# Attention scores of four heads in one run, each head over its own 32 rows of the matmul array

### Which function is being tuned?

```python
logits_s = jnp.einsum('bhid,bhjd->bhij', q_s, k_s) * d ** (-0.5)
dot = jnp.einsum('bhipk,bhjpk->bhij', q_p, k_p)
qsq = jnp.sum(q_p * q_p, axis=(-1, -2))
ksq = jnp.sum(k_p * k_p, axis=(-1, -2))
pdist2 = qsq[..., :, None] + ksq[..., None, :] - 2.0 * dot
logits = logits_s - pdist2 * pscale[None, :, None, None]
attn = jax.nn.softmax(logits, axis=-1)          # b=64, h=8, l=193
out_s = jnp.einsum('bhij,bhjd->bhid', attn, v_s)
...
```

### What was edited?

The k copy keeps its four heads side by side in 128 rows. A score matmul takes 32 rows of q and k, at the head's own partitions, and the loop over heads is innermost, so that four matmuls in a row have four different groups of rows and write four different banks. All four heads' scores are issued at once, after the weighted values of the run before, and all four heads' shifted scores at once, after both halves of `q_shifted`. The maxima, the exponentials and the weighted values stay in two halves; in the weighted values the loops over heads and key tiles change places.

```diff
@@ -567,10 +567,10 @@
         sq = sb("squares", [128, 2, COLS])
         q_2 = [sb(f"q{n}", [128, 2, COLS]) for n in range(2)]
 
-        k_2 = [sb(f"k{n}", [128, HEADS, COLS]) for n in range(2)]
+        k_2 = [sb(f"k{n}", [128, 2, COLS]) for n in range(2)]
         vx2 = [sb(f"v_ext{n}", [ROWS, TILES, HEADS, 32]) for n in range(2)]
         mx = sb("maxima", [ROWS, 2, 2, 2]); mp = sb("max_placed", [ROWS, 2, 2, 64])
-        q2 = [sb(f"q_shifted{e}", [128, HALF]) for e in range(2)]
+        q2 = sb("q_shifted", [128, HALF])
         pt = sb("probs", [ROWS, 4, 2 * HALF])
         osb2 = [sb(f"heads_sb{n}", [128, 2, COLS]) for n in range(2)]
         rsum = sb("recip_sums", [ROWS, TILES, HEADS]); on = sb("heads_norm", [ROWS, TILES, HEADS, HD])
@@ -643,14 +643,12 @@
             nc.gpsimd.memset(oh[:, :, :], 0.0).then_inc(preset, 1)
             for n in range(2):
                 nc.gpsimd.memset(vx2[n][:, :, :, :], 0.0).then_inc(preset, 1)
-                nc.gpsimd.memset(k_2[n][:, :, :], 0.0).then_inc(preset, 1)
-                nc.gpsimd.memset(q2[n][:, :], 0.0).then_inc(preset, 1)
             nc.gpsimd.memset(mp[:, :, :, :], 0.0).then_inc(preset, 1)
             nc.gpsimd.memset(nhalf[:, :], -0.5).then_inc(preset, 1)
-            pool.wait_ge(preset, 9)
+            pool.wait_ge(preset, 5)
             for n in range(2):
                 nc.gpsimd.memset(vx2[n][:, :, :, HD:HD + 1], 1.0).then_inc(preset, 1)
-            pool.wait_ge(preset, 11)
+            pool.wait_ge(preset, 7)
 
             def patches(f):
                 pool.wait_ge(h_mm, f)
@@ -705,7 +703,7 @@
         @block.tensor
         def _(pe):
             T = nc.tensor
-            pe.wait_ge(preset, 11)
+            pe.wait_ge(preset, 7)
 
 
             def embed(f):
@@ -748,14 +746,16 @@
                 last.then_inc(v_mm, 1)
 
 
-            def scores(r, u, hh, q_, k_):
+            def scores(r, u, q_, k_):
                 b, g = u // 2, u % 2
                 for qt in range(2):
                     c = HALF * b + ROWS * qt
-                    last = T.matmul(at[0:ROWS, hh, HALF * qt:HALF * qt + SEQ], lhsT=q_[:, g, c:c + ROWS],
-                                    rhs=k_[:, 4 * g + hh, HALF * b:HALF * b + SEQ], start=True, stop=True)
-                if hh % 2 == 1:
-                    last.then_inc(s_mm, 1)
+                    for hh in range(4):
+                        head = slice(32 * hh, 32 * hh + 32)
+                        x = T.matmul(at[0:ROWS, hh, HALF * qt:HALF * qt + SEQ], lhsT=q_[head, g, c:c + ROWS],
+                                     rhs=k_[head, g, HALF * b:HALF * b + SEQ], start=True, stop=True)
+                        if qt == 1 and hh % 2 == 1:
+                            x.then_inc(s_mm, 1)
 
             def maxima(r, u, e):
                 if e == 0:
@@ -766,22 +766,24 @@
                                     rhs=ident[0:ROWS, 0:ROWS], start=True, stop=True)
                 last.then_inc(mT_mm, 1)
 
-            def shifted_scores(r, u, e, k_):
+            def shifted_scores(r, u, k_):
                 b, g = u // 2, u % 2
-                pe.wait_ge(q2_ready, 8 * r + (2 * u + e + 1))
-                for hh in (2 * e, 2 * e + 1):
-                    for kt in range(2):
-                        c = HALF * b + ROWS * kt
-                        last = T.matmul(at[0:ROWS, hh, HALF * kt:HALF * kt + HALF],
-                                        lhsT=k_[:, 4 * g + hh, c:c + ROWS], rhs=q2[e][:, :], start=True, stop=True)
-                last.then_inc(st_mm, 1)
+                pe.wait_ge(q2_ready, 8 * r + (2 * u + 2))
+                for kt in range(2):
+                    c = HALF * b + ROWS * kt
+                    for hh in range(4):
+                        head = slice(32 * hh, 32 * hh + 32)
+                        x = T.matmul(at[0:ROWS, hh, HALF * kt:HALF * kt + HALF],
+                                     lhsT=k_[head, g, c:c + ROWS], rhs=q2[head, :], start=True, stop=True)
+                        if kt == 1 and hh % 2 == 1:
+                            x.then_inc(st_mm, 1)
 
             def weighted_values(r, u, e, vx):
                 b, g = u // 2, u % 2
                 pe.wait_ge(exp_ready, 8 * r + (2 * u + e + 1))
-                for hh in (2 * e, 2 * e + 1):
-                    for kt in range(2):
-                        n = ROWS - kt
+                for kt in range(2):
+                    n = ROWS - kt
+                    for hh in (2 * e, 2 * e + 1):
                         last = T.matmul(xb[32 * hh:32 * hh + 32, 0:HALF],
                                         lhsT=vx[0:n, 2 * b + kt, 4 * g + hh, :],
                                         rhs=pt[0:n, hh, HALF * kt:HALF * kt + HALF],
@@ -866,10 +868,9 @@
                 for u in range(4):
                     if u < 2:
                         pe.wait_ge(qk_ready, 4 * r + (2 * u + 2))
-                    scores(r, u, 0, q_, k_)
-                    scores(r, u, 1, q_, k_)
                     if u > 0:
                         weighted_values(r, u - 1, 1, vx)
+                    scores(r, u, q_, k_)
                     if u == 0:
                         add_squares(r, 2)
                     if u == 1 and front:
@@ -884,16 +885,13 @@
                         if routing:
                             pe.wait_ge(slot_ready, s + 1)
                         attention_out(q)
-                    scores(r, u, 2, q_, k_)
                     maxima(r, u, 0)
-                    scores(r, u, 3, q_, k_)
                     if u == 0:
                         project(r, 3)
                     if u == 0 and routing:
                         normed2(s, xf2[p])
                     if u == 3 and front:
                         project(f, 1)
-                    shifted_scores(r, u, 0, k_)
                     maxima(r, u, 1)
                     if u == 0 and routing:
                         router(s)
@@ -908,7 +906,7 @@
                         if back:
                             pe.wait_ge(oT_ready, q + 1)
                         values(f)
-                    shifted_scores(r, u, 1, k_)
+                    shifted_scores(r, u, k_)
                     if u == 0 and routing:
                         gate_up(s)
                     if u == 0 and front:
@@ -957,7 +955,7 @@
         @block.scalar
         def _(act):
             A = nc.scalar
-            act.wait_ge(preset, 11)
+            act.wait_ge(preset, 7)
 
             def conv(f):
                 act.wait_ge(emb_mm, f + 1)
@@ -986,10 +984,7 @@
                     x = A.activation(q_[:, n, :], pb[:, 2, 0:COLS], ACT.Identity, bias=m.biasq[:, n:n + 1],
                                      scale=m.scaleq[:, n:n + 1])
                 else:
-                    for hh in range(4):
-                        rows = slice(32 * hh, 32 * hh + 32)
-                        x = A.activation(k_[rows, 4 * (n - 2) + hh, :], pb[rows, 2, 0:COLS], ACT.Identity,
-                                         bias=m.biask[rows, n - 2:n - 1])
+                    x = A.activation(k_[:, n - 2, :], pb[:, 2, 0:COLS], ACT.Identity, bias=m.biask[:, n - 2:n - 1])
                 x.then_inc(qk_ready, 1)
 
             def values(f, vx):
@@ -1141,7 +1136,7 @@
                 b, g = u // 2, u % 2
                 k = slice(64 * e, 64 * e + 64)
                 dve.wait_ge(mT_mm, 8 * r + (2 * u + e + 1))
-                V.tensor_tensor(q2[e][k, :], q_[k, g, HALF * b:HALF * b + HALF], xb[k, 256:256 + HALF],
+                V.tensor_tensor(q2[k, :], q_[k, g, HALF * b:HALF * b + HALF], xb[k, 256:256 + HALF],
                                 ALU.add).then_inc(q2_ready, 1)
 
 
@@ -1283,7 +1278,7 @@
                 slots(step, s)
                 weights(step, s)
 
-            dve.wait_ge(preset, 11)
+            dve.wait_ge(preset, 7)
             step = Steps(dve, own_f, STEPS_F)
             one_hot(step, 1)
             text(step, 1)
```

### What does the profiler show before the change?

One profiled execution on the slowest core, in us unless ns is written; L12 is line 12 of the kernel. 1 busy time (PEld: TensorE's weight loads), 2 busy tenths in 40 slices (PEclk: granted clock), 3 DMA queues, 4 the chain that ended last, 5 costly groups with the idle time before them and its releaser, 6 DMA issues. The chain is left out here.

```text
span 4810.4 us, 52970 instructions
## 1 busy us (share of the span) xinstructions
PE 2830.9 (59%) x15034; PEld 1929.8 (40%) x15035; DVE 2160.5 (45%) x6422; ACT 1079.6 (22%) x2380; POOL 2424.5 (50%) x1285
## 2 busy tenths in 40 slices
PE   4979999999999999674323332333334999300000
PEld 3857666676767777452112121121112555200000
DVE  3035565555656665433555555555533444211111
ACT  0034333333334333141111011101101444100000
POOL 0012333334333433506888888888852000488887
PEclk9989999999999999786555555555556999755555
DMA  4600000000000000052111111111101111111111
GB/s 179 260 5 9 11 11 9 9 8 10 8 6 6 7 5 4 4 174 50 20 21 20 21 20 20 21 20 21 20 14 34 57 58 59 37 31 32 31 31 30
DMA packets 357476, 167.60 MB, mean 35 GB/s; under 512 B 224567, under 2 KB 342793, under 8 KB 353980
## 3 DMA queue, kind: packets, MB, share of 16 engines
q0 software_dynamic: 229376, 51.48, 7.3%
q1 hardware_dynamic: 111420, 107.23, 6.8%
q10 hardware_dynamic: 16640, 8.39, 0.6%
HBM read 103.83 MB, written 62.62 MB: 35 GB/s over the span
## 5 line engine op out<-in xcount | busy, mean ns | idle before, releaser
L674 POOL DMA_INDIRECT scratch_buf<-xf,slot_i x256 | 553.6, 2162 | 146.0 <-issue 142.2
L1526 POOL DMA_INDIRECT scratch_buf<-s_xg,s_slot_i x256 | 563.0, 2199 | 109.8 <-issue 87.8
L1510 POOL DMA_INDIRECT s_gathered<-scratch_y,s_slots x256 | 555.5, 2170 | 99.5 <-issue 59.4
L2166 POOL DMA_INDIRECT o_gathered<-scratch_y,o_slots x256 | 551.9, 2156 | 97.9 <-issue 68.3
L668 POOL TENSOR_TENSOR rstd<-var_eps,nhalf 97x4 f32<-97x4 f32 x32 | 32.5, 1014 | 815.9 <-DVE var_eps L1163 815.9
L755 PE MATMUL scores<-k,q 128*97 128x193 f32 x2048 | 426.3, 342 | 0.0
L775 PE MATMUL scores<-q_shifted,k 128*97 128x194 f32 x2048 | 390.5, 334 | 33.5 <-DVE q_shifted L1144 32.4
L775 PEld LDWEIGHTS scores<-q_shifted,k 128*97 128x97 f32 x2048 | 329.0, 166 | 70.0 <-DVE q_shifted L1144 48.9
L1596 PE MATMUL s_tr_ps<-cst,s_xg 97*128 97x97 f32 x128 | 29.0, 381 | 554.7 <-DVE s_xg L1781 554.7
L755 PEld LDWEIGHTS scores<-k,q 128*97 128x97 f32 x2048 | 311.2, 165 | 70.5 <-issue 46.4
L1136 DVE TENSOR_REDUCE maxima<-scores 97x4 f32<-97x772 f32 x256 | 245.6, 959 | 172.3 <-PE scores L755 167.6
(11 more groups left out here) (379 smaller groups left out, 5940.2 us busy)
## 6 DMA issues: line engine op xcount, KB each, us to landing
patches<-in_xpat SPq DMA_DIRECT2D x16, 2432.0 KB, 8.8
t_rows<-scratch_buf SPq DMA_DIRECT2D x204, 64.0 KB, 1.7
scratch_y<-t_out SPq DMA_DIRECT2D x51, 256.0 KB, 2.3
scratch_buf<-zrow SPq DMA_DIRECT2D x8, 1024.0 KB, 27.3
x_rows<-scratch_buf SPq DMA_DIRECT2D x16, 512.0 KB, 4.3
scratch_y<-x_out ACTq DMA_DIRECT2D x16, 512.0 KB, 6.3
scratch_buf<-xf,slot_i POOLq DMA_INDIRECT x256, 5.2
x_w<-in_w SPq DMA_DIRECT2D x16, 256.0 KB, 6.2
```

The source lines that it names most:

```text
L674: nc.gpsimd.indirect_dma_start(out=d["buf1"], out_offset=bass.IndirectOffsetOnAxis(ap=sli[:, n:n + 1], axis=0), in_=xf[:, n % TILES, :], i ...
L1510: nc.gpsimd.indirect_dma_start(out=ga[:, n, :], out_offset=None, in_=d["y1"], in_offset=bass.IndirectOffsetOnAxis(ap=sl[:, n:n + 1], axis= ...
L1526: nc.gpsimd.indirect_dma_start(out=d["buf2"], out_offset=bass.IndirectOffsetOnAxis(ap=sli[:, n:n + 1], axis=0), in_=xg[:, n % TILES, :], i ...
L2166: nc.gpsimd.indirect_dma_start(out=ga[p][:, n, :], out_offset=None, in_=d["y2"], in_offset=bass.IndirectOffsetOnAxis(ap=sl[p][:, n:n + 1], ...
```

### What were the times without the change?

| what | value |
|---|---|
| time, median of 3 (lowest to highest) | 4816.35 us (4812.11 to 4819.75) |
| span of the profiled execution | 4810.4 us |
| TensorE busy in the whole span | 2830.9 us (59%) |
| TensorE busy from 300 to 1800 us, the steady part of the token stage | 1432.28 of 1500 us, granted clock 0.99 |
| maximum over the scores of two heads (VectorE, L1136) | 256 times, mean 959 ns |
| negated maximum placed (VectorE, L1137) | 317 ns mean from 300 to 1800 us, mostly 170 ns |
| transposed maxima of one half (TensorE, L765) | 0.55 us for its four instructions |
| q_shifted of one half (VectorE, L1144) | 256 times, mean 355 ns |
| exponential of one half (ScalarE, L1003) | 256 times, mean 817 ns |
| between the maxima of half 0 and its shift: hidden (L1176, L1178, second run), xf (L1169, first run) | two of 0.56 us; 2.41 us for its four |
| copy of k into four places (ScalarE, L991) | four of 0.58 us, against one of 0.67 us for q (L986) |
| memsets of k and q_shifted (GpSimd, L646 and L647) | twice 2.69 us and twice 0.26 us, once |
| shifted-score instructions from 300 to 1800 us (L775) | 1804, 64 to a pair: 28.1 pairs |

### Did it help?

Slower: a run takes 2.5% more time than it did.

The kernel became slower: 4936.9 us median (4926.1 to 4952.0, 4 runs) against 4816.6 us, a ratio of 1.0253 (95% interval 1.0233 to 1.0272). The profiled execution has a span of 4933.3 us. From the first exponential of the token stage to the last the kernel before took 1690.7 us (281.2 to 1971.9) and the changed kernel 1815.2 us (280.3 to 2095.5): the 124.5 us between them account for all of the 122.9 us between the two spans. A pair took 52.8 us on average before (1690.7 / 32) and 56.7 us after (1815.2 / 32).

A forecast was written before the change was run, and what follows sets the result against it. TensorE in order and GpSimd's row sending were about level; unstaggered, each run's chain would set 55 us a pair against 53.3. About 60 us over 32 pairs, less 6 for memsets, plus some 15 for the clock: 4885 us, range 4770 to 4985.

The forecast's parts named there:

- 15 us for the clock: TensorE in the token stage: short gaps may lower its granted clock, as to 0.90 after a 3 us wait; some 15 us added.
- 32 pairs at 55 us in place of 53.3: Token stage: 55 us a pair against a mean of 53.3, put at about 60 us more over 32 pairs.
- The chain without the stagger: Token stage: all heads' scores wait for both exponentials of the run before; some 10 us a run with nothing between.
- chains of 15, 11, 12.5 and 16.5 us: A pair's four runs: the chain plus VectorE's work between, output projection, values, router and projection; 55 us a pair.
- The pace of the new matmuls: Scores and shifted scores on TensorE: 1.0 to 1.5 us each group, some 2 to 3 us less a run.
- The other side: Token stage: groups nearer 0.5 us, fillers in the waits, GpSimd's loop alone binds at about 52 us; 4770 us; faster 0.25.
- The memsets: Zeroing for the k copies, dropped by the change: some 6 us less, once.

### Why was the prediction right on the direction, and for the wrong reason?

The prediction was 4885 us, slower, in a range of 4770 to 4985 us. The measured 4936.9 us lies in it, by luck: two of its terms were off in opposite ways. Without its 15 us for the clock it said 4870 us, 120 us above the 4750.5 us that were measured with the clock held up; and the clock was worth 186 us. The sum has a small slip besides: 32 pairs at 55 us in place of 53.3 give 54 us more, not 60.

**The main cause is TensorE's granted clock.** As a share of 2.4 GHz it fell from 0.99 to 0.77 between 300 and 1800 us, and the matmuls that the change leaves alone took 32.0 us a pair in place of 25.0, 1.28 times as long. Matmuls over 128 rows that compute nothing needed (idle matmuls), put into TensorE's waits in the changed kernel, raised the clock to 0.93, brought the unchanged matmuls to 27.4 us a pair and the time from 4936.9 to 4750.5 us, 1.4% under the kernel before. The prediction had this mechanism, but sized it at some 15 us, from the one dip to 0.90 after a wait in the kernel before; the idle matmuls won back 186 us. This is the step that failed most: a term taken from a kernel whose TensorE hardly ever waits, for a kernel that waits in every run. The wait for the maxima alone is, before and after, in the view of the waits between 300 and 1800 us (total, times, longest):

```profile
PE heads_out L765 <- DVE max_placed L1137: 18.7, 30, 1.4
...
PE heads_out L765 <- DVE max_placed L1132: 211.6, 176, 3.9
```

Nor did the clock always need a wait to fall. In the kernel before, TensorE had been busy for 17.96 of 18 us (942 to 960 us, at a clock of 1.00) when the clock went to 0.50, from 961 to 964 us, behind the output projection, which alternates matmuls over 128 rows and over one:

```profile
960.00:966.00 6.00, 6.00 (x25) 4.55 (x26) 1.48 (x3) 0.58 (x1) 0.00 (x0) 0.72 0.00 0
```

The Trainium skill, page "TensorE: Matmul & The Clock Gate", section "What's actually happening", says that the throttled state is the default and that activity releases it. The trace agrees in part: after a wait of 2.10 us for the maxima, in the second run, the shared expert's eight instructions took 1.88 us, against 1.11 us in the kernel before. But a high busy share did not bring the clock back: with the stagger put back and 32 rows a matmul, TensorE was busy for 43.31 of 44 us at a clock of 0.50, and that kernel took 5111.6 us. Against the kernel before, which has nearly the same order and the same busy time (1416 and 1432 of 1500 us, clocks of 0.67 and 0.99), this one has matmuls over 32 rows, two heads at a time, in place of 128, one k copy in place of four, and the changed loops of the weighted values. In the changed kernel idle matmuls over 32 rows gave back 92.9 us, over 128 rows 186.4 us. So both the matmuls over fewer rows and the waits go with the lower clock here; why the chip lowers it is not shown.

**The chain without the stagger was forecast to be the cost, and by itself it was not.** The prediction added up, for each of a pair's four runs, the steps that now follow one another: chains of 15, 11, 12.5 and 16.5 us, 55 us a pair. The changed kernel's pair took 17.2, 11.4, 14.1 and 13.5 us, 56.3 us, so the sum seemed right; but in a pair with the clock held up by idle matmuls the same order took 12.9, 12.8, 10.4 and 13.2 us, 49.3 us, less than the mean of 52.8 us before (the mean of that kernel is 50.9 us, (1908.0 - 278.1) / 32 by its first and last exponential). The first and third run, at clocks of 0.80 and 0.66 in the changed kernel, were some 4 us shorter each at 1.00. The fourth was overestimated by 3 us at either clock. A chain over long matmuls would have been another matter: without the stagger and with 128 rows a matmul the kernel took 5254.4 us.

**The pace of the new matmuls** was put at 1.0 to 1.5 us for a group of sixteen instructions, from the pace of the weighted values (eight in 0.48 us) or half of it, which would be 1.0 to 1.9 us. At the full clock the next instruction on TensorE starts 0.84 us after the group does (1.56 us at half), so the 1.4 us of the chains were nearly 0.6 us too long there, eight times a pair; by estimate that is 4.5 of the 5.7 us between 55 and 49.3. At the mixed clock of the changed kernel a group was busy for 1.27 us on average (268.2 / 26.5 / 8). The Trainium skill, same page, section "The mechanism" of Part 3, says that weight loads overlap running matmuls when the groups of rows differ. The trace fits that: one load over 32 rows takes 0.16 us, and sixteen issue in 0.59 us, where eight over all rows took 1.23 us.

**The other side**, 4770 us with the waits filled and GpSimd's row sending as the limit at 52 us a pair, came near in the number: with the waits filled, and the clock held up by that, the kernel took 4750.5 us, 50.9 us a pair. That GpSimd is the limit there is not shown: between 300 and 1800 us it waited 644.6 us for VectorE ahead of the second `rstd` of a pair, and VectorE waited for the first `rstd` 22.4 us, in 11 of 29 pairs. In the changed kernel VectorE waited for it 2.9 us, against 30.2 us before.

**The memsets**, 6 us, went and brought nothing: GpSimd was done 4 us sooner (its first copy at 244.96 us in place of 248.92), but the first `rstd` ran at 256.88 us as before (256.81).

### What carries over to other kernels?

Cutting TensorE's work, where it is busy nearly all the time, can also change the clock at which it does the rest. Before relying on narrower or shorter matmuls, price the unchanged matmuls at the lower clock as well: here these grew by 7.0 us of TensorE a pair (25.0 to 32.0), nearly half of the 15.4 us by which the two score groups shrank (718.1 / 28.2 = 25.5 to 268.2 / 26.5 = 10.1), and TensorE's idle time grew from 2.4 to 12.5 us a pair (67.7 / 28.2 and 331.2 / 26.5). A quick test is to put matmuls over all rows that nobody needs into the waits: if the kernel gets faster by them, the clock is a loss. A profile with a high busy share doesn't rule it out: with 1416 of 1500 us busy the clock was 0.67 here.

### What did the runs show of the hardware?

- The granted clock can stay at half for 44 us in a row with TensorE busy 98% of the time, in the kernel with the stagger put back (matmuls over 32 rows, two heads at a time). Slow work fills the waits, so the busy share looks healthy (1416 of 1500 us) in the kernel with the lowest clock of all (0.67).
- Less busy, but with matmuls over 128 rows (four heads in one run, without the stagger), the clock was higher: 0.88 at 1245 of 1500 us.
- The clock can fall without a wait: in the kernel before it went to 0.50 for 3 us after TensorE had been busy for 17.96 of 18 us.
- Adding 28 idle matmuls over 128 rows to each pair of the changed kernel made it 186.4 us faster (3.8%); the same over 32 rows 92.9 us.
